# Layers 2 and 3 of a four-layer residual kernel put into one block, with the first two channels of layer 3 handled by halves

**Profile.** The page is one execution under the profiler, slowest core; times in us unless marked ns, Lnnn a source line. Parts: engine busy times, 40 slices in busy tenths (PEclk is TensorE's granted clock), DMA queues, the critical chain, the costliest instruction groups (busy, mean ns, idle before and its releaser), DMA issues. The chain is left out here.

```text
span 2370.8 us, 40217 instructions
## 1 busy us (share of the span) xinstructions
PE 2325.6 (98%) x12322; PEld 2016.9 (85%) x12323; DVE 934.2 (39%) x1814; ACT 604.1 (25%) x873; POOL 654.1 (28%) x583
## 2 busy tenths in 40 slices
PE   8999999999999999999979999999999979999999
PEld 7888888888888888888868888888888869999998
DVE  6853333333333333333131121212111137777776
ACT  3432222222222222222121111111111124444443
POOL 2211111111111111111070230606000046666665
PEclk9999999999999999999989999999999989999999
DMA  5622333333333223223354443434333357777775
GB/s 187 224 89 52 91 85 87 89 86 88 88 90 90 77 78 88 63 73 91 108 164 133 124 142 97 150 115 124 102 92 97 88 194 263 256 257 262 256 258 185
DMA packets 252939, 313.05 MB, mean 132 GB/s; under 512 B 149923, under 2 KB 173028, under 8 KB 252900
## 3 DMA queue, kind: packets, MB, share of 16 engines
q1 hardware_dynamic: 94532, 194.10, 25.1%
q10 hardware_dynamic: 152736, 101.21, 14.8%
q0 software_dynamic: 5632, 17.24, 2.2%
HBM read 208.44 MB, written 104.04 MB: 132 GB/s over the span
## 5 line engine op out<-in xcount | busy, mean ns | idle before, releaser
L1534 PE MATMUL p_x<-w_hi,x_hi 128*128 x1040 | 405.9, 390 | 13.5 <-DVE x_lo L1487 13.5
L1535 PE MATMUL p_x<-w_lo,x_hi 128*128 x1040 | 405.7, 390 | 0.0
L1536 PE MATMUL p_x<-w_hi,x_lo 128*128 x1040 | 405.5, 390 | 0.0
L1159 PE MATMUL p_out<-x_hi,m_hi 128*128 128x512 f32 x1024 | 403.8, 394 | 0.0
L1161 PE MATMUL p_out<-x_hi,m_lo 128*128 128x512 f32 x1024 | 399.3, 390 | 0.0
L1160 PE MATMUL p_out<-x_lo,m_hi 128*128 128x512 f32 x1024 | 399.3, 390 | 0.0
L1534 PEld LDWEIGHTS p_x<-w_hi,x_hi 128*128 128x128 f32 x1040 | 195.9, 188 | 54.4 <-issue 13.7
L1536 PEld LDWEIGHTS p_x<-w_hi,x_lo 128*128 128x128 f32 x1040 | 195.9, 188 | 40.8
L1535 PEld LDWEIGHTS p_x<-w_lo,x_hi 128*128 128x128 f32 x1040 | 195.9, 188 | 40.8
L1161 PEld LDWEIGHTS p_out<-x_hi,m_lo 128*128 128x128 f32 x1024 | 192.2, 188 | 41.1
L1159 PEld LDWEIGHTS p_out<-x_hi,m_hi 128*128 128x128 f32 x1024 | 192.5, 188 | 37.2
(11 more groups left out here) (303 smaller groups left out, 3938.4 us busy)
## 6 DMA issues: line engine op xcount, KB each, us to landing
x_dram<-x_out ACTq DMA_DIRECT2D x258, 256.0 KB, 3.1
x_raw<-x_dram SPq DMA_DIRECT2D x132, 256.0 KB, 2.8
x_raw<-xt_dram SPq DMA_DIRECT2D x64, 512.0 KB, 6.1
x_sb<-x_dram SPq DMA_DIRECT2D x64, 512.0 KB, 5.0
out_dram<-out_sb ACTq DMA_DIRECT2D x64, 512.0 KB, 2.7
t_raw<-kpad_dram SPq DMA_DIRECT2D x64, 384.0 KB, 3.6
t_raw<-kpad_dram SPq DMA_DIRECT2D x64, 320.0 KB, 4.3
w_raw<-w2t_dram POOLq DMA_DIRECT2D x32, 512.0 KB, 4.0
```

Of the source, the lines that this page charges most:

```text
L1159: pe.matmul(out, w_hi, v_hi, start=start, stop=False)
L1534: pe.matmul(out, x_hi[:, k, :], hi, start=(k == 0), stop=False)
L1535: pe.matmul(out, x_hi[:, k, :], lo, start=False, stop=False)
L1536: last = pe.matmul(out, x_lo[:, k, :], hi, start=False, stop=(k == KB - 1))
```

**Old kernel.**

| what | value |
| --- | --- |
| profiled execution | 2372.28 us, its span 2370.8 us |
| TensorE (PE) busy | 2325.6 us, 98% of the span; granted clock 0.992 of full |
| VectorE, ScalarE, GpSimd busy | 934.2, 604.1, 654.1 us |
| layer 2 on TensorE: 65 slots | first matmul at 1197.34 us, last one starts at 1907.26 us |
| PE idle ahead of layer 2's first matmul | 13.5 us, ended by `x_lo` of VectorE |
| first group of layer 3's products, `p_m<-t_hi,d_hi` | starts at 1927.51 us |
| 8 transposes of a turn | 1.97 us for each of the first two, 1.04 us for a later one |
| left-half copy of a slot (ScalarE, L1449), right-half copy (VectorE, L1492) | 0.587 us, 0.692 us |
| store of a batch's part of a slot, 256 KB | 3.1 us from issue to landing |
| load of 256 KB (`x_raw<-x_dram`) and of a channel's 512 KB (`x_sb<-x_dram`) | 2.8 us, 5.0 us from issue to landing |
| split of one Toeplitz strip (GpSimd, L1646 and L1648) at the join | 1.36 us and 3.16 us |

**Reference program.**

```python
def _L2_cond_ref(x, weight, adapter_ids):
    w = weight[adapter_ids]                       # 8 experts, each 1024 x 1024
    return jnp.einsum('bsi,boi->bso', x, w)

def _L3_cond_ref(u, log_dt, C, log_A_real, A_imag, D, length):
    K = _get_kernel(log_dt, C, log_A_real, A_imag, Lq)   # (64 channels, 1024)
    y = jnp.fft.irfft(jnp.fft.rfft(u, n=n) * jnp.fft.rfft(K, n=n)[None], n=n)[..., :Lq]
    y = y + u * D[:, None]
    mask = (jnp.arange(Lq)[None, :] < length[:, None]).astype(u.dtype)
    return y * mask[:, None, :]

x = x + _L0_cond_ref(...)
x = x + _L1_cond_ref(...)
x = x + _L2_cond_ref(x, L2_cond_weight, itok_B_3_7)
x = x + _L3_cond_ref(x, ..., itok_B_78_3631)
```

**Change tried.** Layers 2 and 3 run in one block, `layers23_phase`, with no block boundary between them. In layer 2 the left half of a slot is signalled by TensorE as `left_done` after its 24 matmuls, copied then, and stored on a semaphore of its own; the right half follows on another. Layer 3's buffers lie in rooms of their own where they are needed early (`t_raw`, the first `t_parts`, `mask`), or over layer 2's weights; the strips 0 and 1 are loaded, and strip 0 split, while layer 2 still runs. The iota for the mask stands ahead of GpSimd's first work of layer 2. Channels 0 and 1 of layer 3 are loaded, turned, split and multiplied by left and right halves of their 1024 columns, in an order of their own. Some constants of layers 0 and 1 (`own2`, `gate_bias`, `co`, `lq`, `off`) are moved out of the tiles kept through the kernel.

```diff
-def layer2_phase(nc, keep, across, io):
+def layers23_phase(nc, keep, across, io):
...
+        x_sb = raw_under(nc, "x3_sb", [P, XS, D])
...
+        t_raw = [sb(f"t_raw{i}", [P, TQ]) for i in range(2)]
+        t_parts = [both(nc, "t0", [P, TQ], ctx)]
+        mask = sb("mask", [P, D])
...
+        t_parts.append(both_after("t1", [P, TQ]))
+        out_sb = after_weights("out_sb", [P, XS, D])
+        u_parts = [both_after(f"u{i}", [P, KB, P]) for i in range(2)]
...
+        p_u = p_out[2]
+        p_y = [p_out[3], p_out[1]]
+        p_m = [p_out[0][:, i * HALF:(i + 1) * HALF] for i in range(2)]
...
             def _(sp):
...
+                load_t(0, 0)
+                load_t(1, 1)
                 taken = slots_taken(sp)
...
+                def load_half(h, cols, loaded):
+                    sp.dma_start(x_sb[:, h, cols], io["x3"][0:BATCHES, h, cols]).then_inc(loaded, 16)
+
+                wait_for_stores(left_stored)
+                for h in range(2):
+                    load_half(h, slice(0, HALF), left_loaded[h])
+                wait_for_stores(right_stored)
+                for h in range(2):
+                    load_half(h, slice(HALF, D), x3_loaded[h])
...
             def _(pool):
...
+                pool.iota(mask[:], [[1, D]], base=0, channel_multiplier=0,
+                          allow_small_or_imprecise_dtypes=True).then_inc(iota_ready, 1)
                 pool.sem_inc(w_chunk, 4)
+                pool.sem_inc(t_ready, 2)
                 count = pool.value_load(tbl[0:1, T_COUNT:T_COUNT + 1], min_val=1, max_val=EXPERTS2)
...
+                split(0, 0, 1)
+
+                pool.wait_ge(left_turned, 1)
+                split(1, 1, 1)
...
             def _(act):
...
-                    act.wait_ge(slot_done, s + 2)
-                    act.wait_ge(stored[par], n * 32)
+                    act.wait_ge(left_done, s + 2)
+                    act.wait_ge(left_stored[par], n * 32)
                     act.copy(x3_out[:, par, 0:HALF], p_out[par][:, 0:HALF]).then_inc(left_copied, 1)
-                    act.wait_ge(left_copied, s + 5)
-                    act.wait_ge(right_copied, s + 5)
-                    for m, batch in enumerate((a, b)):
-                        act.dma_start(io["x3"][bass.ds(batch, 1)].rearrange("a t c -> (a t) c"),
-                                      x3_out[m * STEPS:(m + 1) * STEPS, par, :]).then_inc(stored[par], 16)
+                    for copied, stored, cols in ((left_copied, left_stored, slice(0, HALF)),
+                                                 (right_copied, right_stored, slice(HALF, D))):
+                        act.wait_ge(copied, s + 5)
+                        for m, batch in enumerate((a, b)):
+                            act.dma_start(io["x3"][bass.ds(batch, 1), :, cols].rearrange("a t c -> (a t) c"),
+                                          x3_out[m * STEPS:(m + 1) * STEPS, par, cols]).then_inc(stored[par], 16)
...
             def _(pe):
...
+                pe.wait_ge(left_loaded[0], 16)
+                turn_half(0, 0).then_inc(left_turned, 1)
+                pe.wait_ge(left_hi_ready, 1)
+                pe.wait_ge(t_ready, 3)
+                diagonal(0, 0, True)
+                pe.wait_ge(left_loaded[1], 16)
+                pe.wait_ge(left_ready, 1)
+                pe.wait_ge(d_taken, 1)
+                turn_half(1, 0).then_inc(left_turned, 1)
+                square(0)
+                middle(0)
+                pe.wait_ge(x3_loaded[0], 16)
+                turn_half(0, 1).then_inc(turned, 1)
+                pe.wait_ge(left_hi_ready, 2)
+                pe.wait_ge(t_ready, 4)
+                diagonal(1, 0, True)
+                pe.wait_ge(u_ready, 2)
+                diagonal(0, 1, False).then_inc(y_done, 1)
+                pe.wait_ge(x3_loaded[1], 16)
+                turn_half(1, 1).then_inc(turned, 1)
+                square(1)
+                middle(1)
+                turn(2, 2, 1)
+                diagonal(1, 1, False).then_inc(y_done, 1)
+                for n in range(2, XS):
+                    turn(n + 1, (n + 1) % XS, 1 + (n + 1) // XS)
+                    convolve(n, n % 2)
```

More of the change, by code:

```diff
@@ L510, in wide_constants @@
                                        compare_op=ALU.is_ge, fill=0.0))
-                    for first, own in ((0, own_low), (P // 2, keep["own2"])):
+                    for first, own in ((0, own_low), (P // 2, own2)):
                         step(pool.memset(own[:], 2.0))
@@ L1056, in k_angles @@
                     for i in range(3):
-                        dve.tensor_scalar(turns[:, i], turns[:, i], keep["off"][:, i:i + 1], None, ALU.add
+                        dve.tensor_scalar(turns[:, i], turns[:, i], off[:, i:i + 1], None, ALU.add
                                           ).then_inc(k_step, 1)
@@ L1074, in k_tables @@
                     for i, part in ((1, CR), (2, CI)):
-                        dve.tensor_tensor(turns[:, i], turns[:, i], co[:, part, :, None].to_broadcast(wide),
+                        dve.tensor_tensor(turns[:, i], turns[:, i], of_rows[:, part, :, None].to_broadcast(wide),
                                           ALU.mult).then_inc(k_parts, 1)
@@ L1340, in layer2_phase, with after_weights, both_after @@
         x3_out = sb("x3_out", [P, 2, D])
+        TQ = TSTRIP + QSTRIP
+        t_raw = [sb(f"t_raw{i}", [P, TQ]) for i in range(2)]
+        t_parts = [both(nc, "t0", [P, TQ], ctx)]
+        mask = sb("mask", [P, D])
+        room = [w_start]
+        def after_weights(name, shape, dt=F32):
+            size = 4
+            for n in shape[1:]:
+                size *= n
+            room[0] += size
+            assert room[0] <= w_end
+            return nc.alloc_sbuf_tensor_at(name, shape, dt, offset=room[0] - size)
+        def both_after(name, shape):
+            return after_weights(name + "_hi", shape, F32R), after_weights(name + "_lo", shape, F32R)
+        t_parts.append(both_after("t1", [P, TQ]))
+        out_sb = after_weights("out_sb", [P, XS, D])
+        u_parts = [both_after(f"u{i}", [P, KB, P]) for i in range(2)]
+        v_raw = after_weights("v_raw", [P, MID])
+        d_raw = after_weights("d_raw", [P, MID])
+        d_parts = [both_after(f"d{i}", [P, 2, P]) for i in range(2)]
+        mid = after_weights("mid", [P, 2, MID])
         p_out = [ps(f"p_x3_{i}", [P, 2 * HALF]) for i in range(4)]
+        p_u = p_out[2]
+        p_y = [p_out[3], p_out[1]]
+        p_m = [p_out[0][:, i * HALF:(i + 1) * HALF] for i in range(2)]
         first_loaded = across["w2_loaded"]
@@ L1356, in layer2_phase @@
         right_copied = sem("right_copied")
-        stored = [sem(f"x3_stored{i}") for i in range(2)]
+        left_stored = [sem(f"x3_left_stored{i}") for i in range(2)]
+        right_stored = [sem(f"x3_right_stored{i}") for i in range(2)]
         tbl = keep["tbl"]
@@ L1362, in slots_taken, with q_cols @@
             return engine.value_load(tbl[0:1, T_SLOTS:T_SLOTS + 1], min_val=FULL, max_val=SLOTS)
+        t_loaded = [sem(f"t_loaded{i}") for i in range(2)]
+        x3_loaded = [sem(f"x3_loaded{i}") for i in range(XS)]
+        t_hi_ready = sem("t_hi_ready")
+        t_ready = sem("t_ready")
+        left_loaded = [sem(f"x3_left_loaded{i}") for i in range(2)]
+        left_turned = sem("left_turned")
+        left_hi_ready = sem("left_hi_ready")
+        left_ready = sem("left_ready")
+        turned = sem("turned")
+        u_hi_ready = sem("u_hi_ready")
+        u_ready = sem("u_ready")
+        v_taken = sem("v_taken")
+        d_taken = sem("d_taken")
+        d_hi_ready = sem("d_hi_ready")
+        d_ready = sem("d_ready")
+        pool_passed3 = sem("pool_passed3")
+        dve_passed = sem("dve_passed3")
+        mid_done = sem("mid_done")
+        mid_copied = sem("mid_copied")
+        y_done = sem("y_done")
+        y_mixed = sem("y_mixed")
+        straight = sem("straight")
+        out_ready = sem("out_ready")
+        out_stored = [sem(f"out_stored3_{i}") for i in range(XS)]
+        iota_ready = sem("iota_ready")
+        mask_ready = sem("mask_ready")
+        q_strips = bass.AP(tensor=io["kpad"].tensor, offset=QOFF + P, ap=[[KROW, STEPS], [1, P], [1, QSTRIP]])
+        def q_cols(first):
+            return slice(TSTRIP + first - P, TSTRIP + first - P + MID)
         with nc.Block() as block:
@@ L1384, in _, with wait_for_stores @@
                         load(s, s % 2)
+                def wait_for_stores(stored):
+                    for n in range(2):
+                        sp.wait_ge(stored[n], 32 * (FULL // 2 + 1))
+                    for s in range(FULL, SLOTS):
+                        with sp.If(taken > s):
+                            sp.wait_ge(stored[s % 2], 32 * (s // 2 + 2))
+                def load_half(h, cols, loaded):
[6 more added lines that the diff above has]
+                    load_half(h, slice(HALF, D), x3_loaded[h])
+                for n in range(XS):
+                    if n > 0:
```

(213 more changed lines are left out.)

166 lines of the change are left out of this document (46 added, 120 removed).

**Outcome.** Run time stayed within half a per cent, down by 0.47%.

The changed kernel takes 2362.35 us, median of 5 runs (2362.14 to 2362.41), against 2372.86 us (2372.55 to 2374.56) for the kernel before on the same chip: a ratio of 0.9953, 95% interval 0.9943 to 0.9964, or 10.5 us. The profiled execution took 2362.14 us, its span 2360.7 us.

The account below looks back on a forecast made before the run. TensorE, busy for 98% of the span, was taken as the bound. Idle time at the join falling from 15.9 to about 5.5 us gains 10.4, less about 1 (iota), plus about 0.6 (matmuls): 2372.9 - 10 = 2362.9 us, range 2358 to 2368.

Parts of the forecast that it names:

- The left half's early store takes most of the first wait: Join of layers 2 and 3: left loads issued about when layer 2 ends, TensorE turning about 3 us after its last matmul.
- the half slot: End of layer 2: left half of the last slot done about 5.4 us before the last matmul ends, covering copy, issue, landing.
- Strip 0 is split by then, which removes the 3.2 us: Join of layers 2 and 3: strip 0 is already split, so TensorE's third wait of 3.2 us goes.
- Half turns between products hide most of the 3.0 us: Join, second wait of TensorE: half turns placed between products hide most of its 3.0 us.
- the high part: Start of layer 3, after the first turn: TensorE waits about 1 us for the high part of the left half.
- gaps: Start of layer 3: an allowance of 1.5 us of TensorE idle time for gaps in the new order.
- The right half arrives at about 8.5 us, when the left products are about through: Start of layer 3: right half arrives at about 8.5 us, as channel 0's left products, some 4 us, are about through.
- About 1 us is given back by the iota: Start of layer 2: the 0.98 us iota goes ahead of GpSimd's first add, giving back about 1 us.
- The slower matmuls after the gap give 0.6 us: After the join's gap: slower matmuls could add a microsecond of gain, left as about 0.6 us.
- The strongest way to the slower side: Layer 2: half-row stores delay ScalarE's copies, TensorE waits 0.2 us in 65 slots, 13 us, 2376 us; slower by over 0.2%: 0.03.

**Why the prediction was right, and which of its terms were not.**

The main cause of the gain of 10.5 us (2372.86 to 2362.35) is that TensorE's idle time between layer 2's last matmul and layer 3's steady state fell from 15.9 to 5.5 us, 10.4 us less, in a kernel where TensorE is busy with the same matmuls for 2325.8 of 2360.7 us. The forecast was 2362.9 us with a range of 2358 to 2368, and an idle time of about 5.5 us after; 2362.35 us was measured. Four experiments took parts of the change back; their times can be compared with the changed kernel's to about 1 us, so the time from layer 2's last matmul to the end, called the span behind layer 2 here, is given beside them where it matters. It is 463.5 us before and 453.5 us after.

- "The left half's early store takes most of the first wait": right in kind, too large in size. The wait for the channel load fell from 9.7 to 3.6 us, and the forecast said about 3. But the early store is not all of it. With everything else of the change kept and only that store held until the right half was copied, the wait was 7.2 us and the kernel took 2366.55 us. So the early store is worth 3.6 us of the wait, 3.7 us of the span behind layer 2 and 4.2 us of the medians, and not the 5.4 us of half a slot. The store did go out 5.5 us earlier, but 2.0 us were lost behind it: its second transfer took 3.7 us to land instead of 2.3, and from the issue of the load to the first transpose it took 3.3 us instead of 2.7.
- The boundary between the blocks stood in no term of the sum. With one block and the stores by halves, and nothing else of layer 3 changed, the first wait fell from 9.7 to 8.0 us, yet the kernel took 2372.64 us against 2373.84, a ratio of 0.9995 with 1 inside its interval. Read from the links, about 1 us of the 1.7 is the boundary (from landing to load issue 1.6 us before, 0.6 after) and 0.7 us the last store of 128 KB, which landed 2.4 us after its issue where one of 256 KB took 3.1. Both were counted under the half slot, which is why the first wait's forecast still came out near.
- "Strip 0 is split by then, which removes the 3.2 us": right. With channels 0 and 1 still handled whole, loading and splitting the strip ahead took this wait from 3.0 to 0.2 us, the time from 2372.64 to 2369.87 us and the span behind layer 2 from 463.1 to 459.4 us. With the split put after the first turn in the changed kernel, a wait of 5.0 us on it came back; the time was 2366.89 us, and the span behind layer 2 grew by 2.8 us.
- "Half turns between products hide most of the 3.0 us": right. With halves and the left store held, the waits for `u_lo` and `u_hi` are 1.2 and 0.7 us, where whole channels waited 3.1 us for `u_lo` and 0.2 us more. The first wait is 0.6 us shorter too: from load issue to the first transpose it took 2.7 us with halves (1912.88 to 1915.56) and 3.3 us with whole channels (1913.15 to 1916.49). That is 2.0 us of waits and 2.2 us of the span behind layer 2; the medians differ by 3.3 us (2369.87 to 2366.55), more than the waits explain. Forecast were about 1 us for the high part and 1.5 us for gaps, 2.5 us together, and 1.9 us was measured.
- "The right half arrives at about 8.5 us, when the left products are about through": its load was issued at 1912.87 us and landed 2.8 us later, 8.1 us after layer 2's last matmul ended (1907.57), and TensorE did not wait for it.
- "About 1 us is given back by the iota": wrong, it was 0.2 us. The gap ahead of layer 2 went from 13.7 to 13.9 us. The iota ran early in the start of the block. That it would push the chain by its whole length was read from the order of the program, where the row before showed GpSimd's first add after 9.23 us of "issue", which is idle time that the row does not explain.
- "The slower matmuls after the gap give 0.6 us": right in sign, about half in size. The windows of the changed kernel, then of the kernel before, have TensorE's busy time as the second number and its granted clock as the third from the end of each line; 0.50 is the 1.2 GHz level and 1.00 the 2.4 GHz level:

```profile
1907.60:1911.60 4.00, 0.41 (x4) 0.41 (x4) 0.69 (x1) 0.00 (x0) 0.00 (x0) 1.00 0.60 152
1911.70:1918.50 6.80, 6.12 (x26) 5.66 (x25) 3.96 (x4) 2.12 (x5) 4.55 (x2) 0.50 0.64 197
1918.60:1922.00 3.40, 3.40 (x27) 3.27 (x26) 1.53 (x4) 1.91 (x4) 0.00 (x0) 1.00 0.98 374
```

```profile
1907.70:1909.80 2.10, 0.00 (x0) 0.00 (x0) 0.67 (x1) 0.57 (x1) 0.00 (x0) 1.00 0.09 21
1910.00:1930.30 20.30, 6.73 (x26) 5.65 (x27) 4.66 (x7) 5.65 (x9) 8.35 (x5) 0.50 0.65 216
```

  After the change TensorE does 6.1 us of work at the lower level, and before it did 6.7 us. Matmuls of 512 columns start 0.43 us apart at the lower level and 0.23 us apart at the upper one, so about half of each is lost, and the change gives back about 0.3 us. The clock fell within the wait of 9.7 us before. After the change it still stood at 1.00 when the wait of 3.6 us ended, and fell about 0.5 us into the first transposes. By the Trainium skill, TensorE: Matmul & The Clock Gate, "What's actually happening", the two states to be seen are these levels, and the lower one is that of an engine which has been idle; the trace agrees, with 1.00 and 0.50 alone and a fall after each of the two stretches without a matmul.
- The sum also missed a loss: in the steady state of layer 3 a channel now takes slightly longer. The groups of `p_m` give the first and the last start:

```profile
L1872 PE MATMUL p_x<-t_hi,d_hi x10: 280/322/365, 1931.6 to 1959.2; 128*128 128x256 f32 x10
...
L1872 PE MATMUL p_x<-t_hi,d_hi x124: 280/283/365, 1931.6 to 2349.4; 128*128 128x256 f32 x124
```

```profile
L1789 PE MATMUL p_m<-t_hi,d_hi x10: 278/363/574, 1927.5 to 1956.4; 128*128 128x256 f32 x10
...
L1789 PE MATMUL p_m<-t_hi,d_hi x128: 278/322/574, 1927.5 to 2359.5; 128*128 128x256 f32 x128
```

  After: (2349.4 - 1959.2) / 57 channels = 6.846 us. Before: (2359.5 - 1956.4) / 59 channels = 6.832 us. Over 58 channels that is 0.8 us given back. The kernel with one block and whole channels has it too, 6.846 us ((2358.6 - 1954.7) / 59), so it comes with the merged block and not with the halves; what in it, no run here tells apart.
- The strongest way to the slower side, stores by halves that hold ScalarE's copies and make TensorE wait in each slot of layer 2, did not occur: the list of waits has nothing between layer 2's first matmul and the join, in the changed kernel and in the one with one block and whole channels.

Behind layer 2's last matmul the terms close: 10.4 us less idle time, 0.3 us by the clock and 0.8 us lost in the steady state make 9.9 us, and the profiles differ by 10.0 us. That the forecast of the time came out within 0.6 us is in part luck, because terms that were off cancel. The first wait was 0.6 us longer than forecast and the two others 0.6 us shorter. The unforecast 0.8 us in the steady state stands in the place of the 1 us for the iota, of which only 0.2 us came.

**What to carry to other kernels.**

Where a stage reads from DRAM all that the stage ahead wrote, the gap is a chain of copy, store, load and turn, and it is shortened by finishing and storing part of the last piece early, with semaphores that let the dependent loads go by part. Merging the blocks and halving the stores alone shortened a wait from 9.7 to 8.0 us and changed the time by nothing that can be told from zero. It paid once three more steps used the freedom: loading and splitting the strip ahead, taking channels 0 and 1 by halves, and storing the left half early gave 3.7, 2.2 and 3.7 us of the span behind layer 2 (2.8, 3.3 and 4.2 us by the medians). Take a chain's new length from its links measured in the new setting: from the store's issue to the load's issue it was 5.3 us across the boundary with stores of 256 KB, 3.6 us without it and with stores of 128 KB, and 5.0 us when these went out early, while TensorE was still at layer 2.

**What the runs showed of the hardware that was not expected.**

After nearly the same gap ahead of layer 2 (13.7 to 13.9 us), TensorE stayed at the lower clock level for different times in the same code. Matmul starts of the kernel before, and then of the changed one:

```profile
1202.63 0.63 PE L1534 MATMUL p_x<-w_hi,x_hi 128*128 x1
1203.05 0.52 PE L1535 MATMUL p_x<-w_lo,x_hi 128*128 x1
1203.41 0.39 PE L1536 MATMUL p_x<-w_hi,x_lo 128*128 x1
```

```profile
1200.88 0.63 PE L1837 MATMUL p_x<-w_hi,x_lo 128*128 x1
1201.31 0.59 PE L1835 MATMUL p_x<-w_hi,x_hi 128*128 x1
1201.73 0.40 PE L1836 MATMUL p_x<-w_lo,x_hi 128*128 x1
```

The matmuls came up to speed about 5.9 us after layer 2's first one (1197.34) in the kernel before, and about 3.1 us after it (1198.59) in the changed one, so layer 2 took 1.3 us less (1197.34 to 1907.26 against 1198.59 to 1907.18), and TensorE waited nowhere in it in either kernel. The profiles of the four experiments, with the changed kernel's code at this place, have about 3.1, 3.2, 5.1 and 5.6 us; what sets it is open. So a difference of a microsecond between two single profiles can come from here. A comparison that starts at layer 2's last matmul leaves it out.
